# One ring of six PSUM banks for maxima pieces and scores, an earlier second pair, and moved turns in a transformer block

## The diff under test

There are five edits. Maxima pieces and scores from pair 1 on share one ring of six banks in the order in which TensorE issues them, and a matmul waits for the reader of the result six places earlier, VectorE or ScalarE. Each attention step begins with a score and not with a maxima piece. Pair 1 is loaded into a tile of its own (`qk_early`) from stage 12 on, issued by the sync engine's queue and not by ScalarE's, with its rows of ones set at the same stage. The turn and the transfer of the maxima of pair 0 go to later places. The rotary tables are turned in halves, of which the second halves come within stage 0. In the feed-forward part some VectorE, ScalarE and GpSimd work is reordered: the residual additions and operand sums of unit 7, the weight sums of the first units, and the low parts of the weights of unit 1.

```diff
-TURN_FIRST = 14
+TURN_FIRST, EARLY = 14, 12
-RING, NW = 3, 3
+NB = 6
+def result_order():
+    out = [("exp", 0, 0), ("exp", 0, 1)]
+    out += [("max", *item) for item in max_items(-3)] + [("exp", 1, 0), ("exp", 1, 1)]
+    out += [("max", *item) for slot in (-2, -1) for item in max_items(slot)]
+    for first in range(0, NSLOT, 2):
+        items = max_items(first) + max_items(first + 1)
+        turned = turn_pair(first)
+        held = 0 if turned is None else 2
+        for n in range(2):
+            if first + 2 < NSLOT:
+                out.append(("exp", first + 2, n))
+            if not held:
+                out += [("max", *item) for item in items[n:n + 1]]
...
+RESULTS = result_order()
+PLACE = {result: n for n, result in enumerate(RESULTS)}
+        qk_early = sb("qk_early", 4 * S, F32R, 32 * KB)
-        max_bank = [bank[2][:, :], bank[3][:, :], wide[0][:, 0:TC]]
-        exp_bank = [wide[1][:, 0:TC], wide[1][:, TC:2 * TC], wide[0][:, TC:2 * TC]]
+        result_bank = [wide[1][:, 0:TC], wide[1][:, TC:2 * TC], wide[0][:, 0:TC], wide[0][:, TC:2 * TC], bank[2][:, :], bank[3][:, :]]
+        def result_bank_free(eng, n):
+            if n >= NB:
+                kind, a, b = RESULTS[n - NB]
+                if kind == "exp":
+                    eng.wait_ge(exp_done, 2 * a + b + 1)
+                else:
+                    eng.wait_ge(ring_read, NRING * a + b + 1)
+        def stack(pair):
+            return qk_early if pair == 1 else qk[pair % NV]
@@ sync
+                if st == EARLY:
+                    sp.wait_ge(hi_done, NT)
+                    sp.wait_ge(lo_done, low_by_pool(NT - 1))
+                    load_qk(sp, 1)
+                if st == TURN_FIRST + 1:
+                    place_max(0)
...
-                if st == TURN_FIRST:
-                    place_max(0)
@@ tensor: projection stages
                 project_qk(2 * st)
...
-                if st == TURN_FIRST:
-                    turn_maxima(0)
                 if st == 0:
+                    turn_table(0, 1)
                     transpose_xn(4)
                 project_qk(2 * st + 1)
+                if st == 0:
+                    pe.wait_ge(hv_done, 1)
+                    turn_table(1, 1)
...
                 for item in third(items, 2):
                     score(*item)
+                if st == TURN_FIRST:
+                    turn_maxima(0)
@@ tensor: attention steps
                 for n in range(2):
+                    if first + 2 < NSLOT:
+                        score_t(first + 2, n)
                     if turned is None:
                         for item in items[n:n + 1]:
                             score(*item)
-                    if first + 2 < NSLOT:
-                        score_t(first + 2, n)
...
                 for n in range(2):
+                    if first + 3 < NSLOT:
+                        score_t(first + 3, n)
                     for item in rest[n:n + 1]:
                         score(*item)
-                    if first + 3 < NSLOT:
-                        score_t(first + 3, n)
@@ scalar
-            act.wait_ge(qk_mm, NQK)
-            load_qk(act, 1)
@@ vector: feed-forward
-                if u == NJ - 2:
-                    sum_x(1, T1)
+                if u == NJ - 1:
                     sum_x(1, T2)
                 leave_group(u, 1)
...
+                if u == NJ - 1:
                     accumulate(u - 1, 0, 0)
+                    low_x(1, B21)
...
+                elif u:
+                    for t in range(TPC):
+                        accumulate(u - 1, 0, t)
+                    if u + 1 < NJ:
+                        sum_w(u + 1, 1)
...
+                if u == NJ - 2:
+                    sum_x(1, T1)
@@ gpsimd: feed-forward
-                if u:
+                if u == 1:
+                    low_hidden(0, 1)
+                    low_gu(1, 1, (2,))
+                    low_dn(0)
+                elif u:
                     low_hidden(u - 1, 1)
                     low_dn(u - 1)
```

More of the change, by code:

```diff
@@ L141, in gating @@
     return out
+def result_order():
[11 more added lines that the diff above has]
+                out += [("max", *item) for item in items[n:n + 1]]
+        if turned is not None:
+            out.append(("max", turned, NRING - 1))
+        for n in range(2):
+            if first + 3 < NSLOT:
+                out.append(("exp", first + 3, n))
+            out += [("max", *item) for item in items[2 - held + n:3 - held + n]]
+        out += [("max", *item) for item in items[4 - held:]]
+        if turn_pair(first + 1) is not None:
+            out.append(("max", turn_pair(first + 1), NRING - 1))
+    return out
+RESULTS = result_order()
+PLACE = {result: n for n, result in enumerate(RESULTS)}
+assert len(PLACE) == len(RESULTS) == 2 * NSLOT + NRING * (NPAIR - 1)
 def adaln_block(nc, x, c_t, wmod_a, wmod_b, wqkv, wo, wffn, cos, sin, out):
@@ L332, in ring_bank, with exp_bank @@
                 return wide[1][:, (k % 2) * TC:(k % 2 + 1) * TC]
-            return max_bank[(NRING * pair + k) % RING]
-        def ring_before(pair, k):
-            return NRING * pair + k - (2 if pair == 0 else RING) + 1
+            return result_bank[PLACE["max", pair, k] % NB]
+        def exp_bank(slot, u):
+            return result_bank[PLACE["exp", slot, u] % NB]
+        def result_bank_free(eng, n):
[5 more added lines that the diff above has]
+                    eng.wait_ge(ring_read, NRING * a + b + 1)
         def v_bank(i):
@@ L365, in load_qk @@
                 src = qk_scr[b, gg, :, parts, h:h + 2, :].rearrange("d w u t -> d w (u t)")
-                dst = qk[pair % NV][rows * DH:(rows + 1) * DH, :].bitcast(F32).rearrange("p (w n) -> p w n", w=2)
+                dst = stack(pair)[rows * DH:(rows + 1) * DH, :].bitcast(F32).rearrange("p (w n) -> p w n", w=2)
                 eng.dma_start(dst, src).then_inc(qk_in[pair % NV], 16)
@@ L451, in place_max @@
                 for s in range(2):
-                    sp.dma_start(qk[pair % NV][3 * DH + s:3 * DH + s + 1, 0:2 * S].bitcast(F32),
+                    sp.dma_start(stack(pair)[3 * DH + s:3 * DH + s + 1, 0:2 * S].bitcast(F32),
                                  m_rows[pair % 2][2 * NI * s:2 * NI * (s + 1), :].bitcast(F32)).then_inc(m_in[pair % NV], 16)
@@ L602, in transpose_xn @@
                 if i in (4, 5):
-                    pe.wait_ge(table_out, 2)
+                    pe.wait_ge(table_out, 2 * (i - 3))
                 elif i > 5:
@@ L648, in score @@
                 i, k0, width = MAX_PIECES[j]
-                after(pe, ring_read, ring_before(pair, k))
+                if pair:
+                    result_bank_free(pe, PLACE["max", pair, k])
+                else:
+                    after(pe, ring_read, k - 1)
                 if k == 0:
@@ L652, in score @@
                 q0, c0 = u * S + i * P, (2 + u) * S + k0
-                nc.tensor.matmul(ring_bank(pair, k)[:, 0:width], qk[pair % NV][0:3 * DH, q0:q0 + P],
-                                 qk[pair % NV][0:3 * DH, c0:c0 + width], start=True, stop=True).then_inc(scores, 1)
+                nc.tensor.matmul(ring_bank(pair, k)[:, 0:width], stack(pair)[0:3 * DH, q0:q0 + P],
+                                 stack(pair)[0:3 * DH, c0:c0 + width], start=True, stop=True).then_inc(scores, 1)
             def turn_maxima(pair):
-                after(pe, ring_read, ring_before(pair, NRING - 1))
+                if pair:
+                    result_bank_free(pe, PLACE["max", pair, NRING - 1])
+                else:
+                    after(pe, ring_read, NRING - 2)
                 pe.wait_ge(m_step, 3 * (pair + 1))
@@ L666, in score_t @@
                 pair, j = divmod(slot, NS)
-                n = 2 * slot + u
-                after(pe, exp_done, n - NW + 1)
+                result_bank_free(pe, PLACE["exp", slot, u])
                 if j == 0 and u == 0:
                     pe.wait_ge(m_in[pair % NV], 32 * (pair // NV + 1))
-                    pe.wait_ge(k_ones, min(pair, NV - 1) + 1)
-                tile = qk[pair % NV]
+                    pe.wait_ge(k_ones, min(pair, NV) + 1)
+                tile = stack(pair)
                 c = 0
@@ L675, in score_t @@
                     k0 = (2 + u) * S + kt * P
-                    inst = nc.tensor.matmul(exp_bank[n % NW][:, c:c + width], tile[0:3 * DH + 2, k0:k0 + P],
+                    inst = nc.tensor.matmul(exp_bank(slot, u)[:, c:c + width], tile[0:3 * DH + 2, k0:k0 + P],
                                             tile[0:3 * DH + 2, u * S + q0:u * S + q0 + width], start=True, stop=True)
@@ L705, in _, with turn_table @@
             pe.wait_ge(consts, 6)
-            def turn_table(tile, halves):
-                for t in range(NI):
-                    h, t0 = divmod(t, TPC)
+            def turn_table(w, h):
+                tile = (cos_x, sin_x)[w]
+                for t in range(TPC):
+                    x0 = (h * TPC + t) * DH
                     for r in range(4):
```

(83 more changed lines are left out.)

## The computation

```python
mod = (silu(c) @ wmod).reshape(2, 6, 1, -1)
sa, ca, ga, sb, cb, gb = (mod[:, k] for k in range(6))
ga, gb = (sign(g) * maximum(abs(g), 0.25) for g in (ga, gb))
h = layernorm(x) * (1 + ca) + sa
q, k, v = heads(h @ wq.T), heads(h @ wk.T), heads(h @ wv.T)
q, k = rope(q), rope(k)
attn = where(causal, einsum('bhqd,bhkd->bhqk', q, k) / sqrt(32), -inf)
x = x + ga * (merge(softmax(attn) @ v) @ wo.T)
h = layernorm(x) * (1 + cb) + sb
x = x + gb * ((silu(h @ w_gate.T) * (h @ w_up.T)) @ w_down.T)
```

## Where the time went without the edit

| what | value |
|---|---|
| time, median of 3 runs | 1049.95 us (1049.91 to 1052.87) |
| profiled execution, its own time | 1050.01 us |
| its span | 1048.3 us |
| mean granted TensorE clock | 0.987 |
| TensorE matmul busy | 1008.8 us (96%) |
| VectorE busy | 715.4 us (68%) |
| ScalarE busy | 441.0 us (42%) |
| GpSimd busy | 433.6 us (41%) |

### Its profile

The page is one execution under the profiler, slowest core; times in us unless marked ns, Lnnn a source line. Parts: engine busy times, 40 slices in busy tenths (PEclk is TensorE's granted clock), DMA queues, the critical chain, the costliest instruction groups (busy, mean ns, idle before and its releaser), DMA issues. The chain is left out here.

```text
span 1048.3 us, 13650 instructions
## 1 busy us (share of the span) xinstructions
PE 1008.8 (96%) x4785; PEld 736.4 (70%) x4785; DVE 715.4 (68%) x1483; ACT 441.0 (42%) x797; POOL 433.6 (41%) x333
## 2 busy tenths in 40 slices
PE   5999998899999999999999899999999999999998
PEld 4688787555555555554678788888787888888887
DVE  5765775567676776771499777879888655566555
ACT  4634422355555555566354454554443222212220
POOL 2335333133332253333247666665685323232341
PEclk8999999799999999999999899999999999999999
DMA  9363645556465465434506353434564443444322
GB/s 362 113 216 101 171 154 157 135 116 135 99 130 112 99 149 123 95 77 123 166 1 221 161 201 131 179 117 177 202 226 165 162 170 141 161 161 159 106 78 80
DMA packets 40483, 152.67 MB, mean 146 GB/s; under 512 B 9040, under 2 KB 9824, under 8 KB 31328
## 3 DMA queue, kind: packets, MB, share of 16 engines
q1 hardware_dynamic: 32432, 94.66, 27.6%
q10 hardware_dynamic: 7984, 57.15, 18.6%
HBM read 96.74 MB, written 50.47 MB: 140 GB/s over the span
## 5 line engine op out<-in xcount | busy, mean ns | idle before, releaser
L1025 ACT ACTIVATE probs<-wide 128x512 f32<-128x512 f32 x288 | 152.8, 601 | 128.1 <-PE wide L676 119.2
L884 PE MATMUL bank<-x_op,w_op 128*128 128x512 f32 x768 | 182.5, 392 | 4.1 <-DVE hidden L1517 3.3
L884 PEld LDWEIGHTS bank<-x_op,w_op 128*128 128x128 f32 x768 | 144.2, 189 | 35.7 <-DVE hidden L1517 3.3
L699 PE MATMUL bank<-probs,v_all 128*33 128x512 f32 (+3 forms) x768 | 139.0, 494 | 0.0
L884 PE MATMUL wide<-x_op,w_op 128*128 128x512 f32 x576 | 137.5, 393 | 1.3 <-DVE x_res L1523 1.3
L1709 POOL TENSOR_TENSOR hid_lo<-hidden,hid_hi 128x1024 fp32r<-128x1024 f32 x32 | 78.5, 2455 | 129.3 <-ACT hid_hi L1124 129.3
L884 PEld LDWEIGHTS wide<-x_op,w_op 128*128 128x128 f32 x576 | 109.3, 190 | 24.7 <-issue 1.7
L1624 POOL TENSOR_SCALAR_AFFINE_SELECT probs<-probs 128x512 f32<-128x512 f32 (+1 forms) x80 | 44.2, 553 | 188.7 <-ACT probs L1025 188.6
L676 PE MATMUL wide<-qk 98*128 98x512 f32 (+3 forms) x384 | 116.9, 366 | 1.5 <-ACT probs L1025 1.1
L1314 DVE CUSTOM_DVE_ANT_0 bank<-bank,mask 128x128 f32<-128x128 f32 (+3 forms) x160 | 78.6, 501 | 45.8 <-PE bank L653 43.9
L653 PE MATMUL bank<-qk 96*128 96x128 f32 (+2 forms) x240 | 89.2, 379 | 4.6 <-DMA qk<-qk_scr 3.0
(11 more groups left out here) (174 smaller groups left out, 1809.4 us busy)
## 6 DMA issues: line engine op xcount, KB each, us to landing
w_scr<-w_op ACTq DMA_DIRECT2D x16, 1792.0 KB, 6.4
w_op<-w_scr SPq DMA_DIRECT2D x16, 1792.0 KB, 7.4
qk<-qk_scr ACTq DMA_DIRECT2D x45, 512.0 KB, 7.8
qk_scr<-roped_hi SPq DMA_DIRECT2D x32, 256.0 KB
qk_scr<-roped_lo SPq DMA_DIRECT2D x32, 256.0 KB
dn_st<-wffn_dram SPq DMA_DIRECT2D x16, 512.0 KB, 3.8
gu_st<-wffn_dram SPq DMA_DIRECT2D x7, 1024.0 KB, 5.4
x_t<-x_dram SPq DMA_DIRECT2D x16, 256.0 KB, 8.9
```

The lines of the kernel that those rows point to most:

```text
L699: inst = nc.tensor.matmul(bank[half][64 * u:64 * u + DH + 1, q:q + width], v_all[:, v0:v0 + DH + 1], probs[slot % NPB][:, u * TC + c:u * T ...
L884: inst = nc.tensor.matmul(ps_bank(product_bank(m, k)), w_cols(m, wp, w, 1)[:, f * P:(f + 1) * P], x_op[x][:, (2 * xp + f) * TC:(2 * xp + f ...
L1025: nc.scalar.activation(probs[slot % NPB][:, u * TC:(u + 1) * TC], exp_bank[n % NW], ACT.Exp).then_inc(exp_done, 1)
```

## Measured

Faster: a run takes 2.4% less time than it did.

The kernel after takes 1024.01 us (median of six runs, 1022.6 to 1024.7) against 1048.29 us for the kernel before, run beside it: a ratio of 0.9764, 95% interval 0.9739 to 0.979, or 24.3 us less. The forecast was 1035 us with a range from 1027 to 1045; the direction held, the size did not.

A forecast was written before the change was run, and what follows sets the result against it. TensorE, busy for 96% of the span, was taken as the bound; 2.8 + 3.0 + 6.8 + 2 + 1 = 15.6 us off 1049.95 gave 1034.4 us. Predicted: 1035 us, 8 times in 10 between 1027 and 1045 us.

The forecast's parts named there:

- Start of attention: Start of attention: 2.8 us and 3.0 us of two TensorE waits go, and 6.8 us of lower clock come back.
- a wait for the turned maxima: Start of attention, pair 0: 2.8 us of TensorE's 3.20 us wait go, the turn standing behind one more projection.
- a wait for the load of pair 1: Start of attention: TensorE's 3.04 us wait for the DRAM load goes whole, 3.0 us, as pair 1 comes at stage 12.
- the lower clock around them: Around both waits: clock 0.88 over 25 us and 0.62 over 10 us costs 6.8 us, returning if the waits go.
- Feed-forward reordering: Feed-forward part: aims at waits for x_res of 1.3 and 0.8 us; counted at 1 us.
- The ring of six: Steady attention: waits for ACT and VectorE sum to 1.1 us each; with hidden parts counted at 2 us.
- The feared side: 72 attention steps: scores stall 0.3 us each on banks VectorE must read, adding 22 us, about 1056 us; slower: chance 0.07.
- The moved tables: Start of kernel: the tables' second half goes later by as much as it leaves the start; nothing counted.

## Afterwards

### Why the prediction was too small

The kernel became 24.3 us faster (1024.01 against 1048.29 us, ratio 0.9764), where 15 us were forecast. The main cause of the outcome is three gains of comparable size. In the two traced executions they are 10.2 us at the start of attention, from the first maxima piece of pair 0 to the second products block; 9.1 us in the feed-forward part; and 5.8 us in the attention steps, where the ring of six alone gained 8.4 us and the new order gave some back. By the times of runs with one change each, the early load of pair 1 gained 8.1 us, the ring of six 10.3 us, and the two parts of the feed-forward reordering 3.4 and 3.0 us, each within some 2 to 4 us. Two of the three were sized too small, and by the same step: the prediction took every saving as idle time of TensorE or time at its lower clock, and priced ring and feed-forward reordering by the waits it had read for them, 2 and 1 us.

- **Start of attention: right in mechanism, a little too large.** The prediction let 2.8 us of a wait for the turned maxima go, the whole 3.0 us of a wait for the load of pair 1, and 6.8 us for the lower clock around them, 12.6 us in all; the traces show 10.2 us. With the early load alone the stretch fell from 86.6 to 79.1 us and the clock stayed at 1.00, so most of the loss hung on the load's wait. The turn's wait of 3.20 us became 0.45 us and a wait of 0.91 us for VectorE right behind it, so 1.8 us and not 2.8 us went. The rest, some 5.3 us against the 6.8 us, is what the clock gave back.
- **Feed-forward reordering: a term that failed.** It was counted at 1 us, from two waits for x_res of 1.3 and 0.8 us. In the traces it gave 9.1 us, 5.3 in unit 1 and 3.8 in units 6 and 7; by the times of its two parts alone it gave 6.4 us. A wait of 2.89 us for hidden in unit 1, in the same list of TensorE's waits, was not connected with the moved low part of hidden, and behind it the clock fell as it did at the start of attention: 0.58 over 7 us that follow. With that reordering alone the stretch from the first feed-forward product to the first down product fell from 44.8 to 39.2 us. The reordering of VectorE's work in units 6 and 7, run alone, took 4.0 us out of the trace: the 2.1 us of waits for x_res, which stood at the start of unit 8, and a wait of 0.82 us for hidden in unit 6 that had not been counted either; the rest is shorter gaps that were not itemised.
- **The ring of six: the other term that failed.** It was counted at 2 us, from waits of scores and of maxima pieces that sum to 1.1 us each; alone it took 8.4 us out of the attention steps (293.4 to 284.9 us), or 6.8 us against the shortest of four kernels with the old rings and order. The clock was 1.00 in both, so neither kind of saving that the prediction knew covers it: idle time fell by 2.0 us, and 6.4 us went out of the busy time of the same matmuls (287.7 to 281.3 us). Too few banks had cost spacing between matmuls, which the modelled ends show as busy time. A sign stood in the trace before: the 1.1 us that scores waited lie in the last six steps, which hold scores only and took 3.51 us each before and 3.15 us after. On the page "Perfetto Trace Analysis" of the Trainium skill, the opening note says that matmul busy time is a bad measure of closeness to the roofline, because matmuls are pipelined. The traces agree in that the busy time of these matmuls was no floor: the ring alone lowered it by 6.4 us at the same clock.
- **The order: not sized at all.** It was not a gain but a cost. A step begun with a score, with the rings of three kept, made the kernel slower (ratio 1.0086). In the step that was laid out, VectorE's chain of maxima starts 0.28 us later and the last piece waits for it. In the ring of six most of that is absorbed; 2.6 us remain in one pair of traces, which the times do not resolve.
- **The feared side did not come.** The prediction's way to a slower kernel was scores that stall on banks held by VectorE, 0.3 us a step. In the kernel after, TensorE's waits of scores for ScalarE sum to 0.9 us over the span, and none of scores for VectorE is listed.
- **The moved tables: counted at nothing, and nothing is shown.** 1.3 us went before the first maxima piece, inside the scatter of 118.3 to 121.1 us over kernels with the old tables.

The ring also brought a new wait, which the prediction did not have: at the end of attention the products wait for GpSimd's clearing, 1.3 us with all changes, 1.6 us with the ring alone, and no such wait is listed before. In the kernel after, the chain to it is in the trace:

```profile
477.37 1.27 POOL L1720 TENSOR_TENSOR o_cols<-o_cols,o_rec 128x512 f32<-128x512 f32 x1 [3.61 <-DMA o_rec<-rec_scr]
...
478.67 0.63 ACT L1096 ACTIVATE o_hi<-o_cols 128x512 fp32r<-128x512 f32 x1 [1.48 <-POOL o_cols L1720]
479.21 1.07 ACT L1080 ACTIVATE probs<-wide 128x512 f32<-128x512 f32 x2
...
480.34 0.64 POOL L1690 TENSOR_SCALAR_AFFINE_SELECT probs<-probs 128x512 f32<-128x512 f32 x1 [1.33 <-ACT probs L1080]
```

ScalarE takes the last two exponentials only behind the high part of an output, which waits for GpSimd's division of that output, and this for a transfer. What another order of these would give back was not tried.

### What to carry to other kernels

When a diff reorders work on engines off the critical path, look for every wait of the bottleneck engine that ends in their output, and price the clock behind each wait of some 3 us as well as the wait, as a chance: here 3.0 us of waiting cost 7.5 us at the start of attention, and another wait of 2.9 us cost the clock in three of five traces. Judge a ring of buffers by the spacing of matmuls in a step, not by the idle booked to its waits, since three banks cost 8.4 us where 2.6 us of waits for them were listed. In a step whose last result waits for the slowest reader, issue that reader's first item first: putting it second cost 8.9 us with three banks.

### What the runs showed of the hardware

The same wait did not always cost the clock. Three waits of TensorE show it: for the turned maxima (3.20 to 3.21 us), for the load of pair 1 (2.53 to 3.04 us), and for hidden in unit 1 of the feed-forward part (2.87 to 2.92 us). The table gives the granted clock behind each, in one trace of every kernel that has the wait.

| kernel | turned maxima, 7 us | load of pair 1, 14 us | hidden, 7 us |
|---|---|---|---|
| before | 1.00 | 0.54 | 0.58 |
| early load alone | 1.00 | no wait | 1.00 |
| ring of six alone | 0.80 | 0.88 | 1.00 |
| order alone, a score first | 0.76 | 0.52 | 0.59 |
| feed-forward, units 0 and 1 alone | 0.76 | 0.52 | no wait |
| feed-forward, units 6 and 7 alone | 0.79 | 0.54 | 0.76 |

So moving the turn also took away a loss that four of these six traces show; the kernel before and the early load alone, from which the turn's price was read, happen not to show it. With the ring alone, the window behind the turned maxima was

```profile
165.60:172.60 7.00, 6.94 (x25) 5.69 (x26) 3.87 (x7) 0.53 (x1) 0.00 (x0) 0.80 0.40 131
```

For the wait for hidden, the window behind it in the kernel before was

```profile
589.21:596.21 7.00, 7.00 (x19) 5.47 (x20) 5.64 (x12) 3.67 (x6) 2.54 (x2) 0.58 0.42 175
```

and in the kernel with the early load alone the matmul behind the wait and its window were

```profile
579.51 1.65 PE L893 MATMUL bank<-x_op,w_op 128*128 128x512 f32 x6 [2.90 <-DVE hidden L1524]
```

```profile
579.50:586.50 7.00, 6.99 (x31) 5.80 (x32) 5.64 (x12) 3.40 (x6) 2.79 (x2) 1.00 0.36 149
```

So two executions paid 2.9 us for this wait and three up to 2.9 us more (44.8 against 42.0 us for the stretch to the first down product), for the clock at its lower level, 1.2 GHz and not 2.4. On the page "TensorE: Matmul & The Clock Gate" of the Trainium skill, the section "What's actually happening" says that the monitor behind the gate runs free of the kernel's start, so that the point of change varies from run to run. The traces agree, in that the same code met both clocks.

The scatter of the times shrank as well: 20 runs of the kernel before lay between 1043.0 and 1052.6 us, six runs of the kernel after between 1022.6 and 1024.7 us. That a wait which costs the clock only now and then is the reason was not tried.
